# An expert chunk between the two score pairs of a TensorE step

### Which function is being tuned?

```python
h = _layernorm(x) * (1 + ca) + sa
q = h.reshape(B, T, 16, 8).transpose(0, 2, 1, 3)
scores = einsum('bhqd,bhkd->bhqk', q, q) * scale
attn = softmax(scores * m)          # m: 1 where positions agree mod 8, else sigmoid(w)
x = x + ga * merge_heads(einsum('bhqk,bhkd->bhqd', attn, q))
h = _layernorm(x) * (1 + cb) + sb
# gate: normalised top-6 softmax of the router, 0 for the other experts
for e in range(16):
    out = out + h @ expert_w[e] * gate[:, e:e + 1]
x = x + gb * out
```

### What was edited?

In every step that has expert chunks, the first chunk of the step is issued between the scores of the first pair and those of the second. Further chunks of the step keep their place at its end. Before, all chunks of a step stood at its end, or, in steps 4, 8 and 10, between the scores and the sums.

```diff
-            def scores(b, t, i):
+            def scores(b, t, i, j):
...
-                for j in range(2):
-                    apart(pe, expd, b * BU + t * UNITS + 2 * i + j - 1)
-                    (matmuls of pair j)
-                    ins.then_inc(scored, 1)
+                apart(pe, expd, b * BU + t * UNITS + 2 * i + j - 1)
+                (matmuls of pair j)
+                ins.then_inc(scored, 1)
...
             def chunks(b, s, tail, head, prep):
-                if tail:
-                    for q in tail_chunks[s]:
-                        experts(b - 2, q)
+                out_ = [(b - 2, q) for q in tail_chunks[s]] if tail else []
                 if head:
-                    for q in (head_chunks if prep else last_head_chunks)[s]:
-                        experts(b - 1, q)
+                    out_ += [(b - 1, q) for q in (head_chunks if prep else last_head_chunks)[s]]
+                return out_
...
-                    scores(b, t, hh)
+                    mine = chunks(b, s, tail, head, prep)
+                    scores(b, t, hh, 0)
+                    for n, q in mine[:1]:
+                        experts(n, q)
+                    scores(b, t, hh, 1)
...
-                    first_experts = s in (4, 8, 10)
-                    if first_experts:
-                        chunks(b, s, tail, head, prep)
-
                     if hh:
                         sums(g, t, hh - 1)
...
-                    if not first_experts:
-                        chunks(b, s, tail, head, prep)
+                    for n, q in mine[1:]:
+                        experts(n, q)
```

More of the change, by code:

```diff
@@ L1228, in own_class_plain @@
                 return bass.AP(first.tensor, first.offset, [first.ap[0], [step, 2], [1, RB]])
-            def scores(b, t, i):
-                if i == 0:
+            def scores(b, t, i, j):
+                if i == 0 and j == 0:
                     apart(pe, loaded[t % 2], (b * 2 + t // 2 + 1) * 8 * 16)
                 lo, sl = i * P, t % 2
-                for j in range(2):
-                    apart(pe, expd, b * BU + t * UNITS + 2 * i + j - 1)
[L1239 to L1243, removed]
+                apart(pe, expd, b * BU + t * UNITS + 2 * i + j - 1)
+                for cols in others(i):
                     for half, r in HALF_AND_CLASS:
                         rows_, at = half_rows(half), lo + r * RB
-                        ins = mm(ps[r * RB:(r + 1) * RB, 2 * j + half, lo:lo + P], keys[rows_, sl, j, at:at + RB],
-                                 own_class_plain(half, sl, j, lo, r), start=True, stop=True, skip_group_check=True)
-                    ins.then_inc(scored, 1)
+                        mm(ps[r * RB:(r + 1) * RB, 2 * j + half, cols], keys[rows_, sl, j, at:at + RB],
+                           qry[rows_, sl, j, WEIGHED, cols], start=True, stop=True, skip_group_check=True)
+                for half, r in HALF_AND_CLASS:
+                    rows_, at = half_rows(half), lo + r * RB
+                    ins = mm(ps[r * RB:(r + 1) * RB, 2 * j + half, lo:lo + P], keys[rows_, sl, j, at:at + RB],
+                             own_class_plain(half, sl, j, lo, r), start=True, stop=True, skip_group_check=True)
+                ins.then_inc(scored, 1)
             def sums(g, t, i):
```

### What does the profiler show before the change?

How to read it: one execution, slowest core, us unless ns; L and a number is a source line. 1 busy time by engine, 2 the same in 40 slices (tenths; PEclk the granted TensorE clock), 3 DMA queues, 4 the chain that set the end, 5 groups by cost and what they waited for, 6 DMA issues and landing times.

```text
span 473.7 us, 13057 instructions
## 1 busy us (share of the span) xinstructions
PE 377.3 (80%) x4273; PEld 144.4 (30%) x4273; DVE 333.0 (70%) x935; ACT 318.9 (67%) x434; POOL 230.0 (49%) x350
## 2 busy tenths in 40 slices
PE   2569879889987979697896979697996999894570
PEld 2123323343323323242333323232332333332220
DVE  8612743577668867688568867688677875689897
ACT  1439978998695838675694847685685868855270
POOL 3633370414764364624765265723756174336841
PEclk9989998999997989979996999999998999997975
DMA  2589644462263222533254221533234432000010
GB/s 56 200 179 225 211 108 97 109 207 55 53 201 105 60 56 64 172 89 74 52 154 135 58 69 43 193 88 75 52 111 149 99 75 54 1 2 22 2 28 17
DMA packets 38639, 45.00 MB, mean 95 GB/s; under 512 B 4280, under 2 KB 25552, under 8 KB 38608
## 3 DMA queue, kind: packets, MB, share of 16 engines
q1 hardware_dynamic: 38592, 44.60, 34.8%
q10 hardware_dynamic: 16, 0.00, 0.0%
HBM read 23.22 MB, written 21.36 MB: 94 GB/s over the span
## 4 chain that ended last, share of the span: by engine, by line
DVE 38%; PE 21%; issue 15%; POOL 11%; ACT 8%; DMA 2%; DVEq 2%; SPq 1%; POOLq 1%; ACTq 0%
PE ps L1257 8%; PE ps L1279 6%; ACT probs L690 5%; DVE gated L935 4%; DVE xs L790 4%; PE ps L1242 3%; POOL nr L351 3%; POOL acc L509 3%; DVE xt L950 2%; DVE stats L776 2%; DVE att_step L868 2%; PE ps L1187 2%; DVE ffn_step L949 2%; DVE acc L941 2%; POOL nr L349 1%
## 5 line engine op out<-in xcount | busy, mean ns | idle before, releaser
L690 ACT ACTIVATE probs<-ps 128x1024 f32<-128x1024 f32 x256 | 247.8, 1029 | 74.7 <-PE ps L1246 74.6
L509 POOL TENSOR_TENSOR acc<-acc,gated 128x512 f32<-128x512 f32 x75 | 99.4, 1326 | 144.1 <-DVE gated L935 142.1
L1257 PE MATMUL ps<-probs,vals 128*32 128x512 f32 x1024 | 144.5, 638 | 6.3 <-ACT o_sb L682 3.8
L1279 PE MATMUL ps<-we_parts,h_parts 128*128 128x512 f16 x336 | 90.4, 391 | 15.1 <-DVE gated L935 13.8
L1242 PE MATMUL ps<-qry,keys 64*64 64x256 bf16 (+2 forms) x1536 | 81.1, 291 | 13.0 <-ACT probs L690 6.5
L935 DVE TENSOR_TENSOR gated<-ps,gate_n 128x512 f32<-128x512 f32 x75 | 51.1, 689 | 30.1 <-PE ps L1279 20.8
L1242 PEld LDWEIGHTS ps<-qry,keys 64*64 64x64 bf16 x1536 | 36.5, 109 | 87.4 <-issue 54.9
L1246 PE MATMUL ps<-qry,keys 64*64 64x128 bf16 x1024 | 59.7, 224 | 0.0
L790 DVE TENSOR_SCALAR xs<-xt,mv,nr 128x128 f32 (+1 forms) x64 | 37.0, 637 | 24.4 <-POOL nr L351 16.4
L1279 PEld LDWEIGHTS ps<-we_parts,h_parts 128*128 128x128 f16 x336 | 28.0, 99 | 76.7 <-DVE gated L935 27.4
L1187 PE MATMUL ps<-ident,xs 128*128 128x128 f32 x64 | 12.7, 331 | 27.6 <-DVE att L864 20.6
(11 more groups left out here) (171 smaller groups left out, 477.1 us busy)
## 6 DMA issues: line engine op xcount, KB each, us to landing
qry<-qry_scr SPq DMA_DIRECT2D x64, 192.0 KB
qry_scr<-parts SPq DMA_DIRECT2D x8, 768.0 KB, 3.9
keys<-keys_scr SPq DMA_DIRECT2D x64, 96.0 KB
qry_scr<-parts SPq DMA_DIRECT2D x8, 512.0 KB, 3.1
keys_scr<-parts SPq DMA_DIRECT2D x8, 384.0 KB, 2.6
xt<-in_L_attn_x_dram SPq DMA_DIRECT2D x16, 128.0 KB, 4.5
keys_scr<-parts SPq DMA_DIRECT2D x8, 256.0 KB, 2.3
qry_scr<-parts SPq DMA_DIRECT2D x8, 256.0 KB, 2.2
```

Source lines behind the costliest of these rows:

```text
L509: pool.tensor_tensor(acc[:, i], acc[:, i], gated[:, (i * (CPT - 1) + cc - 1) % 2], ALU.add).then_inc(added, 1)
L690: act.activation(probs[:, t % 2, 2 * j:2 * j + 2, i, :], ps[:, 2 * j:2 * j + 2, :], ACT.Exp, scale=SCALE).then_inc(expd, 1)
L1257: ins = mm(ps[VW * hh:VW * hh + VW, SUMS, :], vals[:, i, HG * t + hh, :], probs[:, t % 2, hh, i, :], start=(i == 0), stop=(i == NT - 1), s ...
L1279: ins = mm(ps[:, bank, :], h2_parts_of[other(n)][:, hp, i * P:(i + 1) * P], we_parts[:, wp, CE * cc:CE * cc + CE, :], start=(k == 0), stop ...
```

### What were the times without the change?

| What | Value |
|---|---|
| Median time, three runs | 476.11 us (475.7 to 476.28) |
| Profiled execution: time, span | 475.46 us, 473.7 us |
| Mean granted TensorE clock | 0.928 |
| Busy TensorE / VectorE / ScalarE / GpSimd | 377.3 / 333.0 / 318.9 / 230.0 us |
| Chain that ended last: VectorE / TensorE / issue / GpSimd / ScalarE | 38% / 21% / 15% / 11% / 8% |
| GpSimd's sums waiting for VectorE's evictions | 142.1 us |
| ScalarE's exponentials waiting for scores | 74.6 us |

### What happened to the run time?

Run time went up by 0.94%.

The changed kernel takes 479.44 us (median of six runs, 479.05 to 481.83) against 475.66 us for the kernel before in the same comparison: a ratio of 1.0094, 95% interval 1.0067 to 1.0121, 3.8 us or 0.9% slower.

What follows compares the result with a forecast made beforehand. The prediction took a chain that changes engines as the bound, VectorE setting the end around a sequence's start. Two half-clock stalls at 4.1 us each gave near +8 us, so 484 us, range 475 to 492; about +0.1 us a sequence at full clock.

Steps and rivals of the forecast that it cites:

- slower, 484 us, between 475 and 492: Whole kernel: time forecast after the change, with chances of slower 0.70, same 0.14 and faster 0.16.
- two of four waits bring the half clock: Step 1 chunk waits, long in four of eight sequences: two of the four stalls are followed by half clock.
- the sum: Whole kernel: two half-clock stalls in step 1 at 4.1 us each, near +8 us.
- 4.1 us lost per half-clock stretch: TensorE behind the step 1 wait: profile slices with 9.5 or 7.1 us at half clock lose 4.7 or 3.6 us.
- the idle time in step 1 grows from 2.2 to 4.0 us: TensorE in step 1: the chunk waits behind the first pair only, so idle time grows from 2.19 to 4.0 us.
- at full clock +0.1 us per sequence: Each sequence at full clock: most held-back work is absorbed by VectorE's later 0.88 us wait, leaving about +0.1 us.
- the prediction's way to the other side: Stalls leave the clock alone and the earlier chunk saves VectorE's 0.88 us in most sequences: near 472.5 us; faster 0.16.

### Why was the prediction right, and where its sizes were off?

**The main cause.** The change put every step's first expert chunk between the scores of the two head pairs, and the one chunk that matters is that of step 1 (the second step of a sequence), which waits for an eviction behind VectorE's finishing and statistics. The changed kernel takes 479.4 us, the one before 475.7 us. With only this chunk put back at the end of its step the kernel took 473.7 us; with only this chunk moved and all others as before it took 489.4 us. The second pair, the sums and the turn (the transposes of the sums) stand behind the wait, in TensorE's order, instead of running ahead of it.

**Predicted: slower, 484 us, between 475 and 492.** The direction and the reason held; the measured 3.8 us are less than half of the forecast 8 us. A period of one sequence, from the VectorE instruction that ends TensorE's wait in step 10 to the same instruction of the next sequence, shows the cost of step 1 in two parts. At full clock it takes 53.84 us with the chunk in the changed place and 53.23 us with it at the end of its step: 0.6 us for the held-back work. Where the wait is followed by half clock (1.2 instead of 2.4 GHz) the period is 55.4 us: 1.5 us more. With extra matmuls that keep TensorE busy in the wait no half clock followed, and all four periods became 53.8 us. Up to the end of the eviction a period of either kernel takes the same 23.7 us with and without half clock behind the waits of steps 10 and 13, so that this half clock is not what made the long periods.

**Predicted: two of four waits bring the half clock.** It was two of four, with granted clocks of 1.00, 0.55, 1.00 and 0.55 in the 3 us behind waits of 2.02, 1.99, 1.99 and 1.97 us. That the count came out is luck, for two reasons. The waits were half as long as forecast, and where they were 4.0 or 4.9 us, with only the step 1 chunk moved, all four were followed by half clock. And the kernel before already had half clock behind this wait in two of the four sequences (0.75 and 0.51), which the sum left out; it cost 0.4 to 0.5 us each there, with the sums and the turn ahead of the wait. The number of such stretches did not rise, their price did.

**Predicted: 4.1 us lost per half-clock stretch. This is the step that was mis-sized: it was 1.5 us.** The size was taken from slices of the profile before in which, by their mean clock, the slow level lasted 7.1 or 9.5 us. Here it ended less than 4 us behind the wait: chunk, second pair, sums and turn take from 220.90 to 225.10 us with half clock, 4.20 us, and from 276.26 to 278.94 us without, 2.68 us; the difference is the 1.5 us of the period.

**Predicted: the idle time in step 1 grows from 2.2 to 4.0 us.** In the changed kernel it is 2.0 us, with only the step 1 chunk moved 4.0 or 4.9 us. The forecast took TensorE's arrival at step 1 as unchanged. From the start of the period TensorE now needs 21.4 us to step 1, and 18.5 or 19.7 us where only the step 1 chunk is moved, while the eviction ends after 23.7 us, or 24.1 us in two sequences of the latter. Part of the delay is half clock that the forecast did not see: the first chunk of step 13 now waits for the parts of the normalised rows ahead of the second pair (up to 3.15 us), and in all four sequences the sums behind this wait took 1.77 to 1.93 instead of 1.06 us. With the extra matmuls in step 1 two of the four sequences had no half clock there, and in these TensorE reached step 1 after 20.0 us, 1.4 us sooner. The rest of the delay was not isolated. With the chunk of step 13 put back as well the time stayed the same (473.4 against 473.7 us): the eviction ended 23.7 us behind the start of the period in both.

**Predicted: at full clock +0.1 us per sequence.** This term held. From the end of the eviction to the end of the period the changed kernel takes 30.1 us at full clock, the kernel before 29.96 us in its two sequences with full clock, about 0.15 us less. It is the 0.6 us above less a gain of 0.46 us from the other moved chunks, with which VectorE no longer waits 0.88 us for the chunk of step 5 ahead of its next attention group; that this wait is the whole gain was not isolated. The gain is what the prediction's way to the other side, a time near 472.5 us, had in mind; it comes out when step 1 is left alone, in the 473.7 us, 2 us less than before.

**Not in the sum: the last sequence.** From the last of these periods on, the changed kernel needs 2.7 us more up to the last layer-norm turn. Putting the step 1 chunk back took 1.6 us of them away; the other 1.1 us were not isolated. The four periods together are 2.4 us longer: two half clocks at 1.5 us, less the 0.9 us of the two that the kernel before had, 0.6 us for four sequences at full clock, and 0.35 us less as one eviction of the kernel before came later. The start of the profiled execution, ahead of any chunk, was 1.45 us shorter. So the total owes its place in the range in part to luck: a term that was left out, the last sequence, made up for some of one that was too large.

### What carries over to other kernels?

In an engine that executes in order, an instruction that has to wait belongs behind the ready work, not between its halves: look up for each moved instruction what it waits for and how long, for each step by itself. Here twelve moved chunks gained 2 us and one lost 5.8 us. Price the idle time by what stands behind it at half clock, and by how long the slow level lasts at that place, not by its length elsewhere; and count the half clock that the place had already.

### What did the runs show of the hardware?

Waits of the same length, 1.97 to 2.02 us in one execution, were followed by the 1.2 GHz level twice and by 2.4 GHz twice, while waits of 3.6 us or more in step 1, in the two kernels that had them, were followed by it each time (granted clock 0.50 to 0.62). Length alone does not decide it: in the kernel before, a step 1 wait of 3.01 us was followed by 1.00 and one of 3.11 us by 0.51, and behind its step 10 waits of 3.67 to 3.79 us the transposes ran at full clock twice (0.66 us) and at half clock three times (1.06 to 1.12 us). The Trainium skill, on the page "TensorE: Matmul & The Clock Gate", section "What's actually happening", says that the number of slow matmuls at the start of one and the same kernel varies from run to run; here it varies from wait to wait within one execution.

What half clock costs depends on what waits for the work behind it. In the kernel before, the step 1 wait of the fourth period was also followed by it, and the third was not (granted clock in the third column from the end, mean of 3 us):

```profile
276.70:279.70 3.00, 2.98 (x39) 1.16 (x40) 2.15 (x6) 1.76 (x2) 2.40 (x6) 1.00 0.00 0
330.40:333.40 3.00, 3.00 (x31) 1.23 (x35) 1.77 (x5) 0.92 (x2) 2.40 (x7) 0.51 0.00 0
```

From the end of the eviction on, those two periods took 29.97 and 30.37 us: 0.4 us for half clock, against 1.5 us in the changed kernel. In the kernel before the sums and the turn stood ahead of the wait in TensorE's order. Behind the step 13 wait of the changed kernel half clock followed in all four sequences, and the eviction in step 1 still ended 23.7 us behind the start of the period, as in the two sequences with extra matmuls that had no half clock there: in the periods it cost nothing.

A score pair interrupted by a chunk costs TensorE 0.12 us a step. Two steps one after the other, each with scores, one chunk and sums, by the start of their scores; the timeline of TensorE before, then after:

```profile
396.47 0.36 PE L1242 MATMUL ps<-qry,keys 64*64 64x384 bf16 x4
...
398.78 0.36 PE L1242 MATMUL ps<-qry,keys 64*64 64x384 bf16 x4
```

```profile
400.36 0.36 PE L1240 MATMUL ps<-qry,keys 64*64 64x384 bf16 x4
...
402.79 0.36 PE L1240 MATMUL ps<-qry,keys 64*64 64x384 bf16 x4
```

2.31 us became 2.43 us. The Trainium skill, on the page "TensorEngine Tiling (Array Packing)", section "Key Properties", says that changing the tiling mode drains TensorE; the scores are tiles of 64x64 and the chunk is 128x128, and the 0.12 us more of the trace agree with it, though no run shows that the drain is what they are. With the chunks of steps 1 and 13 at the end it did not show in the time: 473.4 us with split pairs, 474.1 us without.
